# One transformer layer on one core: who splits weights and queries, and where the first unit is loaded from

**Trace summary.** The page is one execution under the profiler, slowest core; times in us unless marked ns, Lnnn a source line. Parts: engine busy times, 40 slices in busy tenths (PEclk is TensorE's granted clock), DMA queues, the critical chain, the costliest instruction groups (busy, mean ns, idle before and its releaser), DMA issues.

```text
span 313.7 us, 4373 instructions
## 1 busy us (share of the span) xinstructions
PE 264.1 (84%) x1518; PEld 153.7 (49%) x1518; DVE 216.1 (69%) x435; ACT 174.2 (56%) x245; POOL 78.9 (25%) x127
## 2 busy tenths in 40 slices
PE   0323439948789999999999999999997999999995
PEld 0323328725442333333233333333535898998985
DVE  2369867988867998998988989888557462451101
ACT  2431758934256776877867767767483613405040
POOL 5775415640456011011011011030031212020000
PEclk9999958978879999999999999999999999999999
DMA  4750002487645544422322000000000001010101
GB/s 104 184 153 22 0 2 74 128 268 234 191 125 142 144 121 125 119 54 67 105 59 77 5 2 2 2 2 2 2 2 0 0 2 51 0 46 7 49 3 50
DMA packets 16356, 21.37 MB, mean 68 GB/s; under 512 B 5238, under 2 KB 12878, under 8 KB 16334
## 3 DMA queue, kind: packets, MB, share of 16 engines
q1 hardware_dynamic: 15386, 19.37, 21.4%
q0 software_dynamic: 768, 1.57, 2.1%
q10 hardware_dynamic: 180, 0.15, 0.1%
HBM read 14.56 MB, written 6.29 MB: 66 GB/s over the span
## 4 chain that ended last, share of the span: by engine, by line
PE 66%; DVE 15%; issue 5%; POOL 5%; DMA 4%; ACT 4%; SPq 2%; DVEq 0%; POOLq 0%; ACTq 0%
PE ps L918 13%; PE ps L950 12%; PE ps L939 11%; PE ps L1036 10%; PE ps L1025 9%; PE ps L1014 3%; DVE z L652 2%; DVE negmax L734 2%; DVE prob L758 2%; POOL h L431 2%; DMA prob<-in_L_ffn_in_weight_dram 2%; PE ps L1105 2%; PE ps L997 2%; DVE parts L760 2%; PE ps L1116 2%
## 5 line engine op out<-in xcount | busy, mean ns | idle before, releaser
L734 DVE TENSOR_REDUCE negmax<-ps 128x1 f32<-128x512 f32 x192 | 123.5, 685 | 18.7 <-PE ps L918 18.1
L577 ACT ACTIVATE prob<-ps 128x1024 f32<-128x1024 f32 x96 | 93.1, 1022 | 37.0 <-PE ps L939 37.0
L950 PE MATMUL ps<-prob,VU 128*32 128x512 f32 x384 | 51.1, 604 | 0.0
L918 PE MATMUL ps<-KS,QS 112*128 112x512 bf16 x96 | 32.3, 406 | 9.4 <-DVE negmax L734 8.3
L618 ACT ACTIVATE parts<-ps,b 128x512 f32<-128x512 f32 x24 | 16.5, 689 | 41.6 <-PE ps L1025 41.4
L1036 PE MATMUL ps<-w,parts 128*128 128x192 f32 x192 | 32.2, 326 | 0.0
L1036 PEld LDWEIGHTS ps<-w,parts 128*128 128x128 f32 x192 | 31.1, 190 | 0.1
L918 PE MATMUL ps<-hid_lo,hid_hi 112*128 112x512 bf16 x96 | 28.9, 382 | 0.0
L400 POOL CAST mparts<-negmax 128x16 bf16<-128x16 f32 x12 | 2.7, 221 | 100.9 <-DVE negmax L734 92.0
L939 PE MATMUL ps<-hid_hi,hid_lo 115*128 115x512 bf16 x96 | 24.9, 379 | 0.1
L939 PE MATMUL ps<-QS,KS 115*128 115x512 bf16 x96 | 24.7, 379 | 0.0
(11 more groups left out here) (135 smaller groups left out, 439.7 us busy)
## 6 DMA issues: line engine op xcount, KB each, us to landing
qk_parts<-parts SPq DMA_DIRECT2D x12, 384.0 KB, 3.5
QS<-qk_parts SPq DMA_DIRECT2D x42, 64.0 KB, 2.3
KS<-qk_parts SPq DMA_DIRECT2D x42, 64.0 KB, 2.2
hid_hi<-qk_parts SPq DMA_DIRECT2D x42, 64.0 KB, 2.2
hid_lo<-qk_parts SPq DMA_DIRECT2D x42, 64.0 KB, 2.2
out_dram<-h SPq DMA_DIRECT2D x4, 384.0 KB, 2.3
prob<-in_L_ffn_in_weight_dram SPq DMA_DIRECT2D x1, 576.0 KB, 5.9
w<-in_L_ffn_out_weight_dram SPq DMA_DIRECT2D x1, 576.0 KB, 6.1
```

The costliest lines, as they stand in the source:

```text
L577: act.activation(prob[:, kt, 2 * pair:2 * pair + 2, :], ps[:, 2 + 2 * pair:4 + 2 * pair, :], ACT.Exp).then_inc(p_ready, 1)
L734: dve.tensor_reduce(negmax[:, bass.ds(unit, 1), t, head].rearrange("p o -> p o"), ps[:, max_bank(TT * head + t, early), :], AX.X, ALU.max, ...
L918: mm(ps[:, max_bank(j, early), :], QS[b % 2][g][0:STACK, head, t * P:(t + 1) * P], KS[b % 2][g][0:STACK, head, :], start=True, stop=True). ...
L950: last = mm(ps[head * TILE_COLS:(head + 1) * TILE_COLS, 6, :], VU[g][:, kt, head, :], prob[:, kt, head, :], start=kt == 0, stop=kt == KT - 1)
```

**Old kernel.**

| stretch of the profiled execution, us | PE busy | DVE busy | ACT busy | POOL busy | granted clock |
|---|---|---|---|---|---|
| 20 to 30 | 1.11 | 8.83 | 1.69 | 6.90 | 1.00 |
| 30 to 40 | 5.22 | 8.64 | 7.60 | 4.69 | 0.95 |
| 40 to 50 | 5.99 | 6.67 | 6.50 | 1.31 | 0.54 |
| 50 to 60 | 9.13 | 9.42 | 9.10 | 6.38 | 1.00 |
| 60 to 70 | 5.30 | 9.07 | 5.52 | 6.17 | 0.81 |
| 70 to 80 | 8.65 | 8.52 | 3.70 | 1.16 | 0.85 |
| 80 to 90 | 7.84 | 6.68 | 3.49 | 3.67 | 0.66 |
| 90 to 100 | 8.22 | 8.07 | 6.83 | 9.32 | 0.99 |
| 100 to 110 | 10.00 | 8.68 | 6.95 | 0.00 | 1.00 |

**Task.**

```python
h = tok_weight[x]                       # x: 4 batches of 512 tokens, 192 channels
y = layernorm(h)
s = round_ln_pow2(max|y| ** 0.35 / max|qkv_weight| ** 0.65)     # one scale per channel, over all tokens
q, k, v = split((y / s) @ (qkv_weight * s).T + qkv_bias)        # 12 heads of 16
h = h + softmax(q @ k.T * 0.25) @ v @ proj_weight.T + proj_bias
h = h + gelu(layernorm(h) @ in_weight.T + in_bias) @ out_weight.T
```

**Modification.**

- The low parts of the weights are subtracted by VectorE out of PSUM, where its maxima of them are taken too; GpSimd did it from a copy that ScalarE made, and that copy is gone.
- Of batches 1 to 3, ScalarE normalises all tiles but two of batch 3. The statistics follow each gathered tile, and the last batch's maxima are taken out of PSUM in two halves.
- The first unit's `QS` and `KS` are filled from `parts` in SBUF; the stores to DRAM come after it.
- Of batches 2 and 3, GpSimd makes part 0 and the rest, ScalarE part 1, GpSimd part 2; VectorE did the rest and part 1, ScalarE part 0.
- Two early maxima follow every tile of batches 2 and 3 (28 in all ahead of the first scores, 24 before).
- The addition of `pbias` to all of `h` moves behind the next unit's `split_maximum`; `vbias`, `pbias` and `b1` are loaded after the gathers.

```diff
-        WEIGHTS_AFTER = ((), (4, 5), (6, 7), ())
+        WEIGHTS_AFTER = ((4, 5), (6, 7), (), ())
+        BY_DVE = (2, 3)
+        BY_POOL = (2, 3)
-        BEFORE_SCORES = 24
-        EARLY = ((0,) * (QKT + TT), (0,) * (QKT + TT), (0, 0, 2, 2, 2, 2, 2), (3, 3, 3, 1, 1, 1, 1))
+        BEFORE_SCORES = 28
+        EARLY = ((0,) * (QKT + TT), (0,) * (QKT + TT), (2,) * (QKT + TT), (2,) * (QKT + TT))
...
-            store_parts(0, (0, 1))
+            def load_first_unit():
+                for part, count in ((0, hi_done), (1, mid_done), (2, lo_done)):
+                    for to, tile, pieces in ((QS[0][0], 0, Q_PART), (KS[0][0], 1, K_PART)):
+                        sp.wait_ge(count, tile + 1)
+                        for n, piece in enumerate(pieces):
+                            if piece == part:
+                                sp.dma_start(to[n * HD:(n + 1) * HD, :, :],
+                                             parts[0:UNIT_CH, 0, tile, part, :]).then_inc(qk_in[0][0], 16)
+            load_first_unit()
+            store_parts(0)
...
-            for n in range(WJ):
-                _, hi, lo = job_views(n)
-                gp.wait_ge(w_raw_done, n + 1)
-                gp.wait_ge(w_hi_done, n + 1)
-                gp.tensor_tensor(lo, raw_weights(n), hi.bitcast(F32), ALU.subtract).then_inc(w_lo_done, 1)
...
+            def highest(b, tile):
+                gp.wait_ge(qk_taken, QKT * b + tile + 1)
+                gp.tensor_copy(parts[:, b % 2, tile, 0, :], qk32[:, tile, :]).then_inc(hi_done, 1)
+                gp.wait_ge(hi_done, QKT * b + tile + 1)
+                gp.tensor_tensor(rest[:, tile, :], qk32[:, tile, :], parts[:, b % 2, tile, 0, :],
+                                 ALU.subtract).then_inc(rest_done, 1)
+            for b in range(BATCH):
+                for tile in range(QKT):
+                    if b == BATCH - 1 and tile == QKT - 1:
+                        split_maximum(0)
+                    if b in BY_POOL:
+                        highest(b, tile)
+                        if tile:
+                            lowest(b, tile - 1)
+                    else:
+                        lowest(b, tile)
+                if b in BY_POOL:
+                    lowest(b, QKT - 1)
...
-            gp.wait_ge(z_done, NT)
-            gp.tensor_tensor(h[:, :, :], h[:, :, :], pbias[:, :].unsqueeze(1).broadcast_to([P, NT, C]),
-                             ALU.add).then_inc(bias_added, 1)
             split_maximum(1)
             for b in range(1, BATCH):
                 for g in range(GROUPS):
                     split_maximum(GROUPS * (b - 1) + g + 2)
+                    if b == 1 and g == 0:
+                        gp.tensor_tensor(h[:, :, :], h[:, :, :], pbias[:, :].unsqueeze(1).broadcast_to([P, NT, C]),
+                                         ALU.add).then_inc(bias_added, 1)
...
+            def normal(b, tiles=range(TT)):
+                act.wait_ge(shifted, b)
+                for t in tiles:
+                    n = b * TT + t
+                    act.activation(z[:, b % 2, t, 0:C], h[:, n, :], ACT.Identity, scale=rstd[:, n:n + 1],
+                                   bias=shift[:, n:n + 1]).then_inc(z_done, 1)
...
+            def middle(b, tile):
+                act.wait_ge(rest_done, QKT * b + tile + 1)
+                act.activation(parts[:, b % 2, tile, 1, :], rest[:, tile, :], ACT.Copy).then_inc(mid_done, 1)
...
+                    if b in BY_POOL:
+                        if tile:
+                            middle(b, tile - 1)
+                        continue
                     act.activation(parts[:, b % 2, tile, 0, :], ps[:, 2 + tile, :], ACT.Identity, bias=qkb_s[:, tile:tile + 1],
...
+            def weight_rest(n):
+                bank, hi, lo = job_views(n)
+                dve.wait_ge(w_hi_done, n + 1)
+                if n < QKV_JOBS:
+                    to = wmax_p[:, 0, n:n + 1] if n < 2 else wmax_p[:, 1, :]
+                    dve.tensor_reduce(to, bank, AX.X, ALU.max, apply_absolute_value=True).then_inc(wmax_steps, 1)
+                dve.tensor_tensor(lo, bank, hi.bitcast(F32), ALU.subtract).then_inc(w_lo_done, 1)
...
                 for tile in range(QKT):
-                    split(b, tile)
+                    if b not in BY_POOL:
+                        split(b, tile)
                     early = early_maxima(early, EARLY[b][tile])
```

More of the change, by code:

```diff
@@ L94, in decoder_layer @@
         rstd = sb("rstd", [P, NT])
+        shift = sb("shift", [P, NT])
         minus_half = sb("minus_half", [P, TT])
@@ L175, in decoder_layer @@
         ids_in = sem("ids_in")
-        gathered = [sem(f"gathered{b}") for b in range(BATCH)]
+        gathered = [sem(f"gathered{t}") for t in range(NT)]
         wq_in, wp_in, w1_in, small_in, w2_in = (sem(n) for n in ("wq_in", "wp_in", "w1_in", "small_in", "w2_in"))
-        consts = sem("consts")
+        consts, shifted, z_rest, late_in = (sem(n) for n in ("consts", "shifted", "z_rest", "late_in"))
         stats_done, aggr_done, rstd_steps, z_done = (sem(n) for n in ("stats_done", "aggr_done", "rstd_steps", "z_done"))
@@ L183, in decoder_layer @@
         turned, untied = sem("turned"), sem("untied")
-        w_turned, w_raw_done, w_hi_done, w_lo_done = (sem(n) for n in ("w_turned", "w_raw_done", "w_hi_done", "w_lo_done"))
+        w_turned, w_hi_done, w_lo_done = (sem(n) for n in ("w_turned", "w_hi_done", "w_lo_done"))
         z_twice, z2_twice = sem("z_twice"), sem("z2_twice")
@@ L300, in _ @@
                                  allow_slow_non_contiguous=True).then_inc(small_in, 16)
-            sp.dma_start(vbias[:, :], qkv_b[2 * C:3 * C].rearrange("(a c) -> a c", a=1).broadcast_to([P, C])).then_inc(small_in, 16)
-            sp.dma_start(pbias[:, :], proj_b.rearrange("(a c) -> a c", a=1).broadcast_to([P, C])).then_inc(small_in, 16)
-            sp.dma_start(b1[:, :], ffn_b1.rearrange("(j p) -> p j", p=P), allow_slow_non_contiguous=True).then_inc(small_in, 16)
+            for t in range(NT - TT, NT):
+                sp.wait_ge(gathered[t], 16)
+            sp.dma_start(vbias[:, :], qkv_b[2 * C:3 * C].rearrange("(a c) -> a c", a=1).broadcast_to([P, C])).then_inc(late_in, 16)
+            sp.dma_start(pbias[:, :], proj_b.rearrange("(a c) -> a c", a=1).broadcast_to([P, C])).then_inc(late_in, 16)
+            sp.dma_start(b1[:, :], ffn_b1.rearrange("(j p) -> p j", p=P), allow_slow_non_contiguous=True).then_inc(late_in, 16)
             sp.dma_start(w2[:, :, :], ffn_w2.rearrange("(j p) c -> p j c", p=P)).then_inc(w2_in, 16)
@@ L326, in load_unit @@
                                          qk_in[b % 2][g], 16)
-            store_parts(0, (0, 1))
+            def load_first_unit():
[8 more added lines that the diff above has]
+            store_parts(0)
             sp.wait_ge(stored[0][0], 16)
             sp.wait_ge(stored[0][1], 16)
-            load_unit(0, 0)
-            store_parts(0, (2,))
+            load_unit(0, 1)
             store_parts(1)
-            load_unit(0, 1)
             store_parts(2)
@@ L368, in gather @@
                         in_offset=bass.IndirectOffsetOnAxis(ap=ids[:, t:t + 1], axis=0),
-                    ).then_inc(gathered[b], 16)
+                    ).then_inc(gathered[t], 16)
             gather(0)
@@ L406, in split_maximum, with lowest @@
                 gp.tensor_tensor(mparts[:, :, 2, :], negrest[:, :, :], mparts[:, :, 1, :], ALU.subtract).then_inc(m_parts, 1)
[L409 to L414, removed]
+            def lowest(b, tile):
+                gp.wait_ge(mid_done, QKT * b + tile + 1)
+                gp.tensor_tensor(parts[:, b % 2, tile, 2, :], rest[:, tile, :], parts[:, b % 2, tile, 1, :],
+                                 ALU.subtract).then_inc(lo_done, 1)
+            def highest(b, tile):
[16 more added lines that the diff above has]
+                    lowest(b, QKT - 1)
             def copy_v(b, g):
@@ L426, in _ @@
             gp.wait_ge(filled, FILLED)
+            gp.wait_ge(late_in, 16 * 3)
             for g in range(GROUPS):
                 copy_v(0, g)
-            gp.wait_ge(z_done, NT)
-            gp.tensor_tensor(h[:, :, :], h[:, :, :], pbias[:, :].unsqueeze(1).broadcast_to([P, NT, C]),
-                             ALU.add).then_inc(bias_added, 1)
             split_maximum(1)
@@ L437, in _ @@
                     split_maximum(GROUPS * (b - 1) + g + 2)
+                    if b == 1 and g == 0:
+                        gp.wait_ge(z_done, NT - len(BY_DVE))
+                        gp.wait_ge(z_rest, len(BY_DVE))
+                        gp.tensor_tensor(h[:, :, :], h[:, :, :], pbias[:, :].unsqueeze(1).broadcast_to([P, NT, C]),
+                                         ALU.add).then_inc(bias_added, 1)
                     gp.wait_ge(pv_done, KT + KT * (GROUPS * (b - 1) + g + 1))
@@ L489, in high_weights @@
                     act.wait_ge(w_turned, n + 1)
-                    act.activation(raw_weights(n), bank, ACT.Copy).then_inc(w_raw_done, 1)
```

(89 more changed lines are left out.)

**After the run.** Run time went down by 3.7%.

The kernel with the change took 305.79 us, the median of four runs (303.63 to 307.01), against 316.38 us before (315.73 to 319.23, four runs): a ratio of 0.9634, with a 95% interval of 0.9564 to 0.9704. Its profiled execution took 303.63 us with a span of 301.7 us; that of before took 315.86 us with 313.7 us. So the profiles show 12.0 us of gain in the span, 1.4 us more than the medians.

A forecast was written before the change was run, and what follows sets the result against it. The attention loop from about 100 us is TensorE's and unchanged; ahead of it VectorE is seldom idle. Norms 4 us, splits 5 and bias addition 1.5 sum to 10.5 us of gain: 306 us, range 299 to 314.

The forecast's parts named there:

- The norms: Stretch ahead of the loop: GpSimd's weight subtractions gone and ten of sixteen normalisations on ScalarE, counted at 4 us.
- the stretching: Batch 1's four normalisations, 5.49 us beside GpSimd's subtractions against 1.25 clear of it in batch 3: 4.2 us.
- The other two parts of this term: In the norms: about 4 us of other normalisations leave VectorE, less 4.4 us for eight subtractions it gets.
- The splits: Ahead of the loop: VectorE drops six splits, 8.7 us; GpSimd's added passes fit beside earlier maxima; 5 us counted.
- the strongest case on the other side: GpSimd's three passes take 2.5 us each, 45 us for six tiles, giving 320 us; slower by over 1%: 0.09.
- The bias addition: End of the stretch: 6.65 us ahead of the second unit's maxima, mostly covered by TensorE's work; moving it counted 1.5 us.
- the queue that was feared on GpSimd: GpSimd's slow split passes hold the first unit's maximum and the copies of v until after 100 us, giving 320 us.

**Why the prediction was right.**

The forecast was 306 us, in a range of 299 to 314; measured were 305.79 us. The places were right. The sizes of the terms were off in both directions: 5.0 us for the 4 counted ahead of the scale, 5.0 to 6.5 for the 5 counted on the splits, 0.3 to 0.6 for the 1.5 counted on the bias addition. That the sum came within 0.2 us of the median is luck, since single runs of one kernel lie 3 us apart.

**The main cause, in two halves.** About half of the gain is made ahead of the scale, and there above all by keeping GpSimd's subtractions of the weights out of VectorE's way. With that part of the change alone (low parts of the weights by VectorE, ten normalisations by ScalarE, statistics by tile, last maxima in halves) the kernel took 311.77 us beside 316.74, 4.97 us less. The kernel before with nothing but a wait that lets the subtractions start later took 314.26 us beside 316.51, 2.25 us less. The other half is the stretch between the first smoothed tile (ScalarE's first `X_hi`, right behind the scale) and the loop's first scores, 47.92 us before and 41.46 after. Up to 1.4 us of this can be TensorE's clock: kernels with the same operations in that stretch took 46.45 to 47.92 us. The rest is mostly VectorE's splits and the load out of SBUF. With the splits of batches 2 and 3 given back to VectorE and all else changed the stretch was 47.24 us and the kernel took 309.21 us, 3.4 more than with the whole change. With the first unit loaded through DRAM again, and the splits moved, the stretch was 44.96 us and the kernel took 308.72 us, 2.9 more. In the medians the two prices about make up the 6.0 us from 311.77 to 305.79. Whether the load, the order of the maxima and the moved bias addition gain anything while VectorE still splits is not settled: without the moved splits they shorten the stretch by 0.6 us (47.24 against 47.82), less than the clock does, but the median by 2.6 (309.21 against 311.77).

**The norms (counted 4 us, measured 5.0).** The step was that four normalisations took 5.49 us because GpSimd was subtracting at the same time. It was right, and one instruction was nearly all of it. In the timeline of before:

```profile
23.34 4.62 DVE L652 TENSOR_SCALAR z<-h,mv,rstd 128x192 f32<-128x192 f32 x1
```

The median one of that batch took 0.37 us. This one lasted until GpSimd's four subtractions, from 24.00 to 27.84 us, were over. With nothing but a wait put in that lets those subtractions start after batch 1 is normalised, the four took 1.40 us. Of the 4.2 us counted for the stretching only 2.38 us then reached the first smoothed tile, because the subtractions met other steps of VectorE. The Trainium skill, on the page "SBUF — State Buffer", section "Who interferes with whom", says that VectorE and GpSimd share a pair of SBUF ports, that a `tensor_scalar` can need it and that whichever comes second is blocked until the other is done. The trace agrees that one of the two waits, but not in the order or the length: the record of the normalisation starts 0.66 us ahead of the first subtraction, at 0.37 us it would have been over by then, and it waited for four instructions (2.89 us for three, 0.98 for the fourth). Why it did so stays open. GpSimd's last gather ran from 23.03 to 23.98 us, but beside the same gather in the kernel with the wait (23.19 to 24.14 us) the four took their 1.40 us.

The other two parts of this term, some 4 us of normalisations handed over and 4.4 us of subtractions taken on, were counted as nearly cancelling. Measured, the ten normalisations that ScalarE took over are worth 1.13 us at the first smoothed tile; in the time, 312.45 us without them against 311.77, they are within the spread. With that whole part of the change alone the tile started 4.88 us earlier; the 1.4 us that are left of this belong to the subtractions gone from GpSimd, the statistics by tile and the last maxima in halves, which no run tells apart.

**The splits (counted 5 of 8.7 us, measured 5.0 to 6.5 with the load).** The 8.7 us were too many: given back to VectorE, the six splits kept it busy for 6.6 us. The 5 us counted came out all the same, for two reasons. First, the load out of SBUF was named only as what makes room, and given no price; it is worth 2.9 us in the median. Second, GpSimd was taken at no more than 1.381 us a pass, 4 us a tile and 25 us in all; its three passes took 0.687, 1.159 and about 1.15 us, and all six tiles were done in 19.5 us, from 57.16 to 76.64 us. That is also why the strongest case on the other side, 2.5 us a pass and 320 us, did not come. VectorE's operation beside it is now a maximum out of PSUM, and that takes 684 ns before and after. The same page and section of the Trainium skill say that a `tensor_reduce` never contends for the shared pair on this chip, and the 684 ns agree.

**The bias addition (counted 1.5 us, measured 0.3 to 0.6).** This step was oversized. From the first scores to the third group of products the loop took 101.96 - 90.81 = 11.15 us before and 89.65 - 79.10 = 10.55 us after, and all that is gained behind the first scores is 0.3 us. The 6.65 us in the chain were mostly covered, since TensorE waited only 0.59 us for the maxima that stood behind it. No run put the addition back alone, but in the three other kernels that have it at its old place this wait was 0.60, 1.20 and 1.24 us, and with the whole change there is none.

**What sets the end of the stretch now.** The chain of waits after (start, length, what):

```profile
66.64 0.62 POOL parts L418
...
71.41 0.15 POOL mparts L400
...
73.25 1.17 POOL prob L420
74.47 0.51 issue
74.98 0.31 ACT v_all L607
75.30 0.48 ACT mrows L578
75.80 3.17 DMA QS<-mrows
78.97 0.14 issue
79.10 0.81 PE ps L1006 x2
```

GpSimd's splits of batch 3 stand ahead of the split of the first unit's maximum, and ScalarE's copy of that maximum (`mrows`) stands behind its own part of the last split, which waits for GpSimd until 74.41 us; the turned maximum had been there since 73.1 us. TensorE then waits 2.02 us for the DMA. So the queue that was feared on GpSimd is there, but the first scores start behind it at 79.10 us and not after 100.

How much the new order of the maxima gives by itself stays open: with the old order the times lay between 302.73 and 309.96 us.

**What to carry to other kernels.**

When the mean of one group is far above its usual time, look for the single instruction in it and for what runs on GpSimd over the same span. Moving either one in time shows the price with one line, before any work is given to another engine. A transfer that lets an engine start earlier is worth most once other work is off that engine; give it a price of its own, and test such parts by taking out one at a time. Before a microsecond between two marks is put down to an edit, compare the same stretch in kernels where its operations are the same: here it moved by 1.4 us with the clock alone.

**What the runs showed of the hardware.**

- A VectorE operation of 0.37 us from SBUF to SBUF lasted 4.62 us beside four GpSimd subtractions that followed each other without a gap (24.00 to 27.84 us), though its record starts 0.66 us ahead of them. It did not get in between them. That was the exception: a normalisation that started at 32.67 us beside two such subtractions (32.55 to 34.58 us) lasted 1.05 us, and with the subtractions held back four steps of 0.14 to 0.17 us lasted 0.45 to 0.76 us each, until the subtraction under way was over.
- TensorE's clock moved one stretch by 1.4 us with no operation changed. Four kernels took 42.98 to 43.09 us from the first smoothed tile to TensorE's turn of the first maximum. From there to the first scores two of them took 4.83 and 4.84 us, at a granted clock of 0.66 and 0.73 from 80 to 90 us (part of the time at the lower level of 1.2 GHz), with 0.41 to 0.42 us for a product of v. The other two took 3.45 and 3.47 us at 1.00, the level of 2.4 GHz, with 0.27 us for the same product. From the first smoothed tile on TensorE had done the same operations up to there in all four; why the clock fell in two of them the runs don't show.
